# LayerNorm rows made by ScalarE with a scale and a bias column, on a one-core AdaLN transformer block

### What is the reference?

```python
mod = (silu(c) @ wmod).reshape(B, 6, 1, C)            # B=4, T=256, C=256
sa, ca, ga, sb, cb, gb = ...                          # ga, gb: sign * max(|.|, 0.25)
h = layernorm(x) * (1 + ca) + sa
x = x + ga * attention(h)                             # 16 heads, causal, float32, biases
h = layernorm(x) * (1 + cb) + sb
x = x + gb * ternary_ffn(h)                           # gate/up 2*1024, silu, rms norm, down; weights in ternary groups of 64
def layernorm(x): return (x - mean(x)) / sqrt(var(x) + 1e-5)
```

### What was edited?

ScalarE makes the rows: `xn = rstd * x + nbias` with one activation for each row block, `rstd` and `nbias` being per-partition columns. VectorE's `moments` negates the mean, GpSimd multiplies it by `rstd` to `nbias` after the power. Statistics have a place for each of the eight layer norms, `xn` has two buffers. On ScalarE's list, `normalized1(0)` stands behind the reordering of the q and k weights; `normalized1(1)` ahead of `qk(0)`; `normalized1(2)` ahead of the gate row; `normalized1(3)` ahead of the weight signs and `qk(2)`. `normalized2(i-1)` follows the first exponential of item i, and the last one follows silu 2 and a hidden split of item 2.

```diff
-        stat = sb("stat", [P, QB, 2])
-        vareps = sb("vareps", [P, QB])
-        rstd = sb("rstd", [P, QB])
-        xn = sb("xn", [P, QB, C])
+        stat = sb("stat", [P, 2 * B, QB, 2])
+        vareps = sb("vareps", [P, 2 * B, QB])
+        rstd = sb("rstd", [P, 2 * B, QB])
+        nbias = sb("nbias", [P, 2 * B, QB])
+        xn = [sb(f"xn{i}", [P, QB, C]) for i in range(2)]
...
-            def rsqrt(ready, count, out_, in_, done):
+            def rsqrt(ready, count, n, done, biased):
                 pool.wait_ge(ready, count)
-                nc.gpsimd.tensor_tensor(out_[:, :], in_[:, :], expo[:, :], ALU.pow).then_inc(done, 1)
+                nc.gpsimd.tensor_tensor(rstd[:, n, :], vareps[:, n, :], expo[:, :], ALU.pow).then_inc(done, 1)
+                pool.wait_ge(done, count)
+                nc.gpsimd.tensor_tensor(nbias[:, n, :], stat[:, n, :, 0], rstd[:, n, :], ALU.mult).then_inc(biased, 1)
...
+            def normalized(src, n, done):
+                for q in range(QB):
+                    nc.scalar.activation(xn[n % 2][:, q, :], src[:, q, :], ACT.Identity,
+                                         scale=rstd[:, n, q:q + 1], bias=nbias[:, n, q:q + 1]).then_inc(done, 1)
+
+            def normalized1(b):
+                act.wait_ge(x_in[b], 16)
+                act.wait_ge(nbias_ready, b + 1)
+                if b >= 2:
+                    filled(act, "trA", b - 2)
+                normalized(xs[:, b, :, :], b, xn_ready)
+
+            def normalized2(b):
+                act.wait_ge(nbias2_ready, b + 1)
+                if b < 2:
+                    filled(act, "trA", B - 2 + b)
+                else:
+                    filled(act, "tr2", b - 2)
+                normalized(x1_of(b), B + b, xn2_ready)
...
+            normalized1(0)
             modulated1(0)
+            normalized1(1)
             qk(0)
             modulated1(1)
+            normalized1(2)
             filled(act, "grow")
...
             cast_weights(2)
+            normalized1(3)
             weight_signs(0)
             weight_signs(1)
             qk(2)
...
                     probabilities(i, u)
+                    if u == 0 and i >= 1:
+                        normalized2(i - 1)
...
+                        if u == 2 and i == B - 1:
+                            normalized2(i)
...
-            def moments(src, ready):
+            def moments(src, n, ready):
                 link(*[nc.vector.bn_stats(bnst[:, q, :], src[:, q, :]) for q in range(QB)])
-                link(*[nc.vector.bn_aggr(stat[:, q, :], bnst[:, q, :]) for q in range(QB)])
-                nc.vector.tensor_scalar_add(vareps[:, :], stat[:, :, 1], LN_EPS).then_inc(ready, 1)
-
-            def normalized(src, n, rsq, done):
-                dve.wait_ge(rsq, n)
-                for q in range(QB):
-                    nc.vector.tensor_scalar(xn[:, q, :], src[:, q, :], stat[:, q, 0:1], rstd[:, q:q + 1],
-                                            ALU.subtract, ALU.mult).then_inc(done, 1)
+                link(*[nc.vector.bn_aggr(stat[:, n, q, :], bnst[:, q, :]) for q in range(QB)])
+                link(nc.vector.tensor_scalar_add(vareps[:, n, :], stat[:, n, :, 1], LN_EPS))
+                nc.vector.tensor_scalar(stat[:, n, :, 0], stat[:, n, :, 0], -1.0, None, ALU.mult).then_inc(ready, 1)
...
             def layernorm1(b):
                 dve.wait_ge(x_in[b], 16)
-                if b >= 1:
-                    filled(dve, "trA", b - 1)
-                if b >= 4:
-                    filled(dve, "tr2", b - 4)
-                moments(xs[:, b, :, :], var_ready)
+                moments(xs[:, b, :, :], b, var_ready)
                 if b == 3:
                     threshold(0)
-                normalized(xs[:, b, :, :], b + 1, rstd_ready, xn_ready)
...
                 elif f:
                     hidden(i - 1, 2)
-                normalized2(i)
```

More of the change, by code:

```diff
@@ L224, in adaln_block @@
         dve_step, pool_step = sem("dve_step"), sem("pool_step")
-        var_ready, rstd_ready, xn_ready = sem("var_ready"), sem("rstd_ready"), sem("xn_ready")
+        var_ready, rstd_ready, nbias_ready, xn_ready = (
+            sem(n) for n in ("var_ready", "rstd_ready", "nbias_ready", "xn_ready"))
         parts_out = [sem(f"parts_out{i}") for i in range(3)]
@@ L234, in adaln_block @@
             sem(n) for n in ("part_ready", "shift_ready", "shift_in"))
-        xn2_var, rstd2_ready, xr_ready, x1_ready, xn2_ready, h2lo_ready = (
-            sem(n) for n in ("xn2_var", "rstd2_ready", "xr_ready", "x1_ready", "xn2_ready", "h2lo_ready"))
+        xn2_var, rstd2_ready, nbias2_ready, xr_ready, x1_ready, xn2_ready, h2lo_ready = (
+            sem(n) for n in ("xn2_var", "rstd2_ready", "nbias2_ready", "xr_ready", "x1_ready", "xn2_ready", "h2lo_ready"))
         silu_ready, hhi_ready, hlo_pool, rinv_ready, gated_ready, out_ready, out_sent = (
@@ L537, in rsqrt1 @@
             def rsqrt1(b):
-                rsqrt(var_ready, b + 1, rstd, vareps, rstd_ready)
+                rsqrt(var_ready, b + 1, b, rstd_ready, nbias_ready)
             def rsqrt2(b):
-                rsqrt(xn2_var, b + 1, rstd, vareps, rstd2_ready)
+                rsqrt(xn2_var, b + 1, B + b, rstd2_ready, nbias2_ready)
             rsqrt1(0)
-            pool.wait_ge(rstd_ready, 1)
+            pool.wait_ge(nbias_ready, 1)
             nc.gpsimd.memset(kst[0][KS:KX, :, :], 1.0).then_inc(ones_ready, 1)
@@ L549, in _ @@
                 nc.gpsimd.memset(vz[i][:, :, :, :], 0.0).then_inc(vz_zero, 1)
-            pool.wait_ge(rstd_ready, 2)
+            pool.wait_ge(nbias_ready, 2)
             pool.wait_ge(vz_zero, 2)
@@ L905, in moments2 @@
                 dve.wait_ge(x1_ready, b + 1)
[L906 to L910, removed]
+                moments(x1_of(b), B + b, xn2_var)
             def h2_low(b):
@@ L1116, in transposed @@
                         last = nc.tensor.transpose(bank(step, b)[:, t * T + q * P:t * T + (q + 1) * P],
-                                                   xn[:, q, t * P:(t + 1) * P], ident[:, :])
+                                                   xn[b % 2][:, q, t * P:(t + 1) * P], ident[:, :])
                 return last
```

### What does the profiler show before the change?

One profiled execution on the slowest core, in us unless ns is written; L12 is line 12 of the kernel. 1 busy time (PEld: TensorE's weight loads), 2 busy tenths in 40 slices (PEclk: granted clock), 3 DMA queues, 4 the chain that ended last, 5 costly groups with the idle time before them and its releaser, 6 DMA issues.

```text
span 216.8 us, 4111 instructions
## 1 busy us (share of the span) xinstructions
PE 173.1 (80%) x1590; PEld 142.9 (66%) x1590; DVE 160.3 (74%) x263; ACT 102.2 (47%) x152; POOL 112.7 (52%) x104
## 2 busy tenths in 40 slices
PE   7399992791809976750989999799997899999992
PEld 2277691680507755540867798697887669998992
DVE  2729868558896999989687999828879426688573
ACT  4410549599203320340593337943537790176470
POOL 5719069911992859399806586735025870133021
PEclk9857998599555999995599999999999699999997
DMA  6998389996801169010030960001000000010101
GB/s 206 277 369 261 95 186 183 314 194 101 239 2 47 52 124 171 3 50 0 3 97 3 186 112 0 3 0 51 3 3 0 0 3 3 0 53 0 50 3 48
DMA packets 14167, 18.96 MB, mean 87 GB/s; under 512 B 1082, under 2 KB 12224, under 8 KB 13252
## 3 DMA queue, kind: packets, MB, share of 16 engines
q1 hardware_dynamic: 13864, 17.64, 32.5%
q10 hardware_dynamic: 284, 1.05, 1.2%
HBM read 14.42 MB, written 4.20 MB: 86 GB/s over the span
## 4 chain that ended last, share of the span: by engine, by line
PE 41%; DVE 29%; issue 11%; ACT 7%; DMA 5%; POOL 3%; SPq 2%; POOLq 0%; DVEq 0%; ACTq 0%
PE U L1218 8%; DVE xn L775 7%; PE X L1194 5%; DMA kst<-qk_parts 4%; PE X L1127 4%; DVE rden L889 3%; DVE nmax L871 3%; PE U L1236 2%; PE U L1146 2%; PE U L1169 2%; POOL rstd L431 2%; PE U L1127 2%; DVE wmask L796 2%; PE X L1236 2%; DVE qk L848 2%
## 5 line engine op out<-in xcount | busy, mean ns | idle before, releaser
L661 ACT ACTIVATE probs<-U 128x768 f32<-128x768 f32 x32 | 25.8, 816 | 29.5 <-PE U L1175 29.4
L871 DVE TENSOR_REDUCE nmax<-U 128x2 f32<-128x512 f32 x32 | 21.9, 686 | 18.1 <-PE U L1152 17.9
L1218 PE MATMUL U<-h2p,wguT 128*128 128x256 f32 x256 | 32.1, 282 | 0.0
L1218 PEld LDWEIGHTS U<-h2p,wguT 128*128 128x128 f32 x256 | 30.4, 188 | 0.6 <-DVE nmax L873 0.5
L431 POOL TENSOR_TENSOR rstd<-vareps,expo 128x2 f32<-128x2 f32 x8 | 7.8, 973 | 36.9 <-DVE vareps L770 36.9
L1169 PE MATMUL U<-qst,kst 98*128 98x256 bf16 x64 | 14.7, 317 | 13.7 <-DVE nmax L873 5.7
L669 ACT ACTIVATE sg<-U 128x512 f32<-128x512 f32 x16 | 9.6, 599 | 31.4 <-PE U L1218 31.3
L889 DVE RECIPROCAL rden<-X 128x256 f32<-128x256 f32 x8 | 14.0, 1750 | 8.5 <-PE X L1194 8.5
L775 DVE TENSOR_SCALAR xn<-xs,stat,rstd 128x256 f32<-128x256 f32 x8 | 16.4, 2084 | 3.3 <-POOL rstd L431 3.3
L1146 PE MATMUL U<-kst,qst 96*128 96x256 bf16 x64 | 14.6, 315 | 5.2 <-DMA kst<-qk_parts 5.2
L485 POOL TENSOR_TENSOR hsq<-hsq 128x512 f32<-128x512 f32 x9 | 12.4, 1376 | 10.8 <-ACT hsq L680 10.5
(11 more groups left out here) (136 smaller groups left out, 459.8 us busy)
## 6 DMA issues: line engine op xcount, KB each, us to landing
qk_parts<-qkp SPq DMA_DIRECT2D x12, 256.0 KB, 2.3
wraw<-in_L_ffn_w_gate_up SPq DMA_DIRECT2D x2, 1024.0 KB, 12.5
kst<-qk_parts SPq DMA_DIRECT2D x4, 384.0 KB, 5.6
qst<-qk_parts SPq DMA_DIRECT2D x4, 384.0 KB, 8.1
xs<-in_L_attn_x SPq DMA_DIRECT2D x4, 256.0 KB, 7.9
wmod_sb<-in_L_wmod ACTq DMA_DIRECT2D x1, 1024.0 KB, 9.7
qst<-qk_parts SPq DMA_DIRECT2D x4, 256.0 KB, 5.7
kst<-qk_parts SPq DMA_DIRECT2D x4, 256.0 KB, 7.1
```

Source lines behind the costliest of these rows:

```text
L661: nc.scalar.activation(probs[:, u, :], ring("st", b, u)[:, :, :].rearrange("p a n -> p (a n)")[:, 0:UW], ACT.Exp, scale=SCALE).then_inc(fr ...
L871: nc.vector.tensor_reduce(nmax[:, 1, 2 * u:2 * u + 2], r[:, 0, :].rearrange("p (h n) -> p h n", n=T), axis=AX.X, op=ALU.max, negate=True)
L1218: last = mm(ring("gu", b, u)[:, g, i * T:(i + 1) * T], wguT[:, n % CT, col:col + P], h2p[:, n // CT, n % CT, :], start=(n == 0), stop=(n = ...
```

### How fast was the old version?

| | |
|---|---|
| median of 3 runs | 217.12 us (216.80 to 217.39) |
| profiled execution, its own time | 218.67 us |
| span of its profile | 216.8 us |
| busy: TensorE / VectorE / ScalarE / GpSimd | 173.1 / 160.3 / 102.2 / 112.7 us |
| share of the last-ending chain: TensorE / VectorE / ScalarE / GpSimd | 41% / 29% / 7% / 3% |
| share of that chain by VectorE's `xn` (L775) | 7% |
| `xn` on VectorE, 128x256, 16 instructions | from 0.40 to 4.2 us each |
| ScalarE, signs of a third of the weights (L692), mean of one | 1.90 us |
| ScalarE, first exponential of the softmax after 1.28 us of table load | starts at 55.87 us |

### What happened to the run time?

Slower: a run takes 1.2% more time than it did.

| | before | after |
|---|---|---|
| median | 216.96 us (216.39 to 217.39) | 219.28 us (218.95 to 220.50) |
| ratio | | 1.0119, 95% interval 1.0071 to 1.0167 |
| profiled execution / its span | 218.67 / 216.8 us | 220.50 / 218.7 us |
| busy VectorE / ScalarE / GpSimd | 160.3 / 102.2 / 112.7 us | 134.6 / 109.4 / 116.7 us |
| share of the last-ending chain: VectorE / ScalarE / GpSimd | 29% / 7% / 3% | 12% / 13% / 8% |

A ratio is taken between the means of the executions, without any that lies more than 1.5% above the fastest of its kernel, so it differs a little from the quotient of the medians. The change made the kernel 1.2% slower. VectorE lost 25.7 us of work and ScalarE gained 7.2 us, and still the end came later.

What follows compares the result with a forecast made beforehand. The prediction took VectorE's in-order list, drawn out beside GpSimd, as the bound where the change acts. Terms -1.2 +0.9 -0.8 +0.9 summed to -0.2 us, forecasting 216.9 us, range 213.5 to 219.8.

Steps and rivals of the forecast that it cites:

- fourth layer norm: Ahead of item 0's exponentials: ScalarE waits at this layer norm until about 57 us, third exponential near 69 instead of 66, +3 us.
- the opening: Start of the kernel: ScalarE makes the first rows only after its weight reordering, +0.9 us on the opening chain.
- First layer norm: Start of the kernel: ScalarE's pair ends near 10.7 us, VectorE's was done at 9.77 us; +0.9 us.
- Item 0: Item 0's second layer norm: 7 us gained, but GpSimd's later threshold column leaves -1.2 us, earlier terms included.
- Items 1, 2 and 3: Their second layer norms: +0.9 us (ScalarE full), about -0.8 us, and +0.9 us at the last (ScalarE nearly full).
- The named way to slower: Weight chain holds back item 0's whole gain, items 1 and 2 give nothing: 219.0 us; slower had chance 0.41.

### Why was the prediction wrong?

The forecast was no change (216.9 us, -0.2 us); the kernel became 1.2% slower (219.28 against 216.96 us). The main cause is the place of the fourth layer norm in ScalarE's in-order list: with that pair alone moved from ahead of the weight signs to behind the second exponential, the kernel took 213.11 us against 218.09 us for the kernel before, ratio 0.979 instead of 1.012, about 7 us. The second cause is the move of the pairs of items 1 to 3, with the lower clock seen beside it, 4.3 us, and the third the opening, about 1.8 us. Without all three the change is worth 4.6% (207.98 against 218.09 us). The prediction had the fourth layer norm and the opening in its sum; what it had wrong is the part behind item 0.

- **First layer norm, predicted +0.9 us: right.** ScalarE came to the rows only behind its weight reordering. In six traces with the rows on ScalarE the first transposes start 3.2 us behind the start of that reordering, which with the 7.55 us of the kernel before makes 10.8 us against 9.82. The trace of the change shows +1.5 us, of which 0.6 is a later arrival of the weights. With the rows of this layer norm alone back on VectorE the kernel was 0.8% faster than the changed one, 1.8 us, but the intervals leave about 0.5 to 3.2 us, so another size than the predicted one is not shown.
- **Second and third layer norm, not in the sum.** From the first transposes to the shift columns of item 0, VectorE's small casts at 51.51 us, the change won 2.6 us (from +1.5 to -1.1). No run moves these two alone.
- **Fourth layer norm, predicted +3 us by the third exponential: right against the kernel before.** From the shift columns just before it that exponential lost 3.3 us (from -1.1 to +2.3). ScalarE stood 7.83 us, and VectorE 6.46 us behind it. The prediction took this cost as a part of moving the rows; it was a matter of order alone: with the pair placed two exponentials later, the third exponential starts at 60.28 instead of 68.22 us and the threshold at 106.50 instead of 111.74 us. At the end that order is worth about 7 us, more than the +3 of the sum.
- **Item 0, predicted a gain of 7 us, of which the threshold column leaves 1.2: right.** The gain was 8.5 us (from +2.3 to -6.2), the threshold began 1.6 us earlier than before (111.74 against 113.38 us), and VectorE waited 2.52 us for GpSimd there.
- **Items 1, 2 and 3, predicted +0.9, -0.8 and +0.9 us, +1.0 in all: this is the step that failed.** From VectorE's shift columns of item 2 (127.16 us before the change, 124.32 behind it) to the end the change lost 4.8 us. The pairs of items 1 and 3 cost about what was predicted: 0.8 us from the score steps ahead of item 1's rows to the down projection (7.37 against 6.55 us), and 1.3 us behind the last exponential. Item 2 gave nothing back: VectorE was free 1.2 us earlier, but TensorE waited 1.74 us at the transposes for ScalarE's rows, and the last exponential of item 3 stayed at +0.7 us. Between two runs in which TensorE stayed at 2.4 GHz there, item 2's rows cost 1.0 us more on ScalarE than on VectorE (8.44 against 7.47 us from its score steps to the weighted values). And the sum had no term for TensorE's clock: 1.1 us were lost ahead of item 1's rows, where a gate projection at 1.2 GHz took 3.57 instead of 2.11 us, and 1.55 us in the down projection (5.56 against 4.01 us). In a second execution that projection ran at 2.4 GHz, but a later stretch at 1.2 GHz was longer. With the rows of these three items back on VectorE the loss was 0.3 us instead of 4.8, and the kernel took 216.39 us against 218.09 us for the kernel before. TensorE also stayed at 2.4 GHz from 119 to 213 us there, so it stays open how much of this is the rows' own cost and how much is the clock's.
- **The named way to slower**, 219.0 us because the weight chain takes back the whole gain of item 0 and items 1 and 2 give nothing, met the time by luck: item 2 gave nothing, but 2.8 us were still won at 124 us and were lost after that.

What a pair costs on ScalarE was read well from the rows: 1.08 us, 0.59 us for one. The Trainium skill, "ScalarE: Activation LUTs", section "What ACT_TABLE_LOAD costs", has 186 ns plus 0.833 ns for an element and about 93 ns for each pointer column, an estimate of 585 ns for 256 elements with scale and bias columns; the trace agrees. VectorE's rows took 0.41 us for one at the end of the kernel before, where GpSimd stood idle, and 4.2 us at 97 us, beside a GpSimd instruction of 4.04 us; in the changed kernel it was VectorE's cast that took 3.32 instead of 0.73 us beside GpSimd. The Trainium skill, "GPSIMD Engine Reference", section "Key points", states contention on SBUF interfaces that the two share, for VectorE instructions in a 2-port mode or with two SBUF inputs; the times agree, but in which mode these instructions ran no trace shows.

### What carries over to other kernels?

When work moves to an engine with idle time, ask what stands behind it in that engine's list: a wait for one late input holds everything queued there, here 8.2 us of signs, copies and a table load that needed nothing of it. The busy share (ScalarE 47%) said there was room; the stretch decides. Where ScalarE had no gap for 8 us, which the trace of the kernel before shows already (133.0 to 142.3 us), or stood on TensorE's path, the rows of items 1 to 3 were better left on VectorE although they took it longer. Try the order before judging the move: the same move, placed where its inputs are ready and kept to the layer norms where it pays, was 4.6% faster instead of 1.2% slower.

### What was unexpected of the hardware?

The same program, with TensorE's waits for ScalarE equal to the hundredth of a microsecond, stood at the lower clock from 139 to 143 us in one execution (a projection of 5.56 us) and not in another (4.06 us). The stretch at the lower clock that starts at 170 us, and that the kernel before has too, ended at 173.5 us in the first and at 177.5 us in the second (1.51 and 2.79 us for the weighted values). A difference in clock between two traces is therefore not by itself a property of the program. The Trainium skill, "TensorE: Matmul & The Clock Gate", section "What's actually happening", calls the number of slow matmuls at the start of a kernel "run-variable"; these traces show the like in mid-kernel.
